# First message layer of a two-network graph kernel: squares by block, norms inside the build, one root chain in two parts, turns among the next products

## What was changed

The first layer of the fast path gets functions of its own on the three engines; the general path keeps the old code. ScalarE squares each block of sums when it is copied out, six of them during the build. TensorE adds the norms of 21 tiles after the first half of the last block's sums, the other four behind the first projection. The two root chains become one, over both sums side by side, run in two parts: for tiles 0 to 7 inside the projection loop, for the rest behind it. ScalarE does the scaled positive rows in place of VectorE. The turns use other banks: four groups stand among the projections, nine among the products of the next layer's first pass, which no longer waits for all of them. Two scratch tiles move. The old code of the general path is left out here.

```diff
         abs_w = parts[:, 3200:3200 + W_SLOTS * P].rearrange("p (s f) -> p s f", s=W_SLOTS)
-        diag_fits = parts[:, 4800:4800 + 7 * P].rearrange("p (n f) -> p n f", n=7)
+        abs_first = region1[:, 0:W_SLOTS * P].rearrange("p (s f) -> p s f", s=W_SLOTS)
+        diag_fits = region3[:, 0:7 * P].rearrange("p (n f) -> p n f", n=7)
         diag_fit = parts[:, 4800:4800 + P]
...
         LN_LATE = 10
+        ROW_PARTS = ((0, 8), (8, TILES))
+        TURN_LAG = 8
...
+            def first_layer():
+
+                v = nc.vector
+                dve.wait_ge(sums0_out, BLOCKS)
+                dve.sem_inc(blocks_out, BLOCKS)
+                dve.wait_ge(w2_ready, 8 * DMA)
+                factor, other, total = (tiny[:, k, :] for k in (1, 6, 7))
+                unit, length, scaled = (tiny[:, k, :] for k in (4, 5, 2))
+                dve.wait_ge(norm_ready, 1)
+                step(v.tensor_copy(total, psum[:, 7, BLOCK:BLOCK + TILES]))
+                inverse_norms(factor, other, total)
+                step(v.tensor_scalar(factor, factor, scales[:, 0:1], None, ALU.mult))
+                step(v.tensor_tensor(factor, factor, norm0, ALU.mult))
+
+                def unit_factors(n):
+
+                    t0, t1 = ROW_PARTS[n]
+                    both, inv, half = (tiny[:, k:k + 2, t0:t1] for k in (8, 4, 10))
+                    dve.wait_ge(ss_ready, n + 1)
+                    dve.wait_ge(h1_squared, t1)
+                    step(v.tensor_scalar(both, both, 1e-37, None, ALU.max))
+                    rsqrt(inv, both, half)
+                    step(v.tensor_scalar(unit[:, t0:t1], unit[:, t0:t1], 1e12, None, ALU.min))
+                    step(v.tensor_tensor(scaled[:, t0:t1], tiny[:, 8, t0:t1], unit[:, t0:t1], ALU.mult))
+                    step(v.tensor_tensor(scaled[:, t0:t1], scaled[:, t0:t1], length[:, t0:t1], ALU.mult))
+                    v.tensor_scalar(scaled[:, t0:t1], scaled[:, t0:t1], 1e12, UNIT_SCALE, ALU.min, ALU.mult).then_inc(rns_ready, 1)
+
+                def low_rows(t0, t1):
+
+                    for t in range(t0, t1):
+                        dve.wait_ge(hi1_ready, t + 1)
+                        v.scalar_tensor_tensor(parts1[:, t, 1, :], out0[:, t, :], scaled[:, t:t + 1], parts1[:, t, 0, :],
+                                               ALU.mult, ALU.subtract).then_inc(lo1_ready, 1)
+
+                for t in range(TILES):
+                    dve.wait_ge(proj_ready, t + 1)
+                    tmp = proj_tmp[:, t % 2, :]
+                    step(v.tensor_tensor(tmp, psum[:, t % 4, 256:512], bias0[:], ALU.add))
+                    v.scalar_tensor_tensor(out0[:, t, :], psum[:, t % 4, 0:256], factor[:, t:t + 1], tmp, ALU.mult, ALU.add).then_inc(proj_done, 1)
+                    if t > 0:
+                        positive_squares(t - 1)
+                    if t == ROW_PARTS[0][1] + 1:
+                        unit_factors(0)
+                positive_squares(TILES - 1)
+                low_rows(0, 4)
+                unit_factors(1)
+                low_rows(4, TILES)
+                norm1 = tiny[:, 3, :]
+                step(v.tensor_tensor(norm1, tiny[:, 9, :], length, ALU.mult))
+                step(v.tensor_tensor(norm1, norm1, unit, ALU.mult))
+                return norm1
...
-                dve.wait_ge(ss_ready, 1)
-                inverse_norms(tiny[:, 5, :], tiny[:, 6, :], tiny[:, 8, :])
-                dve.wait_ge(h1_squared, TILES)
-                norm1 = tiny[:, 3, :]
-                for _ in range(2):
-                    step(nc.vector.tensor_tensor(tiny[:, 9, :], tiny[:, 9, :], tiny[:, 5, :], ALU.mult))
-                inverse_norms(tiny[:, 4, :], norm1, tiny[:, 9, :])
-                nc.vector.tensor_scalar(tiny[:, 4, :], tiny[:, 4, :], UNIT_SCALE, None, ALU.mult).then_inc(rns_ready, 1)
-                dve.wait_ge(rns_ready, 1)
-                for g in range(len(GROUPS2) + 2):
-                    if g < len(GROUPS2):
-                        t0, n = GROUPS2[g]
-                        inv = tiny[:, 5, t0:t0 + n].rearrange("p (t o) -> p t o", o=1).broadcast_to((P, n, 256))
-                        nc.vector.scalar_tensor_tensor(out0[:, t0:t0 + n, :], out0[:, t0:t0 + n, :], 0.0, inv, ALU.max, ALU.mult
-                                                       ).then_inc(h1_ready, 1)
-                    if g >= 2:
-                        t0, n = GROUPS2[g - 2]
-                        for t in range(t0, t0 + n):
-                            dve.wait_ge(h1_ready, g - 1)
-                            dve.wait_ge(hi1_ready, t + 1)
-                            nc.vector.scalar_tensor_tensor(parts1[:, t, 1, :], out0[:, t, :], tiny[:, 4, t:t + 1], parts1[:, t, 0, :],
-                                                           ALU.mult, ALU.subtract).then_inc(lo1_ready, 1)
...
+                    norm1 = first_layer()
...
+            def sum_squares(b):
+
+                c0, c1 = b * BLOCK, (b + 1) * BLOCK if b < BLOCKS - 1 else PAD
+                act.wait_ge(sums0_out, b + 1)
+                nc.scalar.activation(squares[:, c0:c1], agg0t[:, c0:c1], ACT.Square).then_inc(sq_ready, 1)
+
             for q in range(PAIRS):
                 act.wait_ge(pair_done, q + 1)
                 nc.scalar.activation(adj_dests[:, :, 2 * WIN * q:2 * WIN * (q + 1)],
@@ -1745,6 +1805,8 @@
                 b, at = divmod(q - 2 * BATCH_PAIRS * BLOCK_BATCHES - FIRST_SUMS, BATCH_PAIRS * BLOCK_BATCHES)
                 if b >= 0 and at == 0:
                     first_sums(b)
+                if b >= 0 and at == 1:
+                    sum_squares(b)
...
-            nc.scalar.activation(squares, agg0t, ACT.Square).then_inc(sq_ready, 1)
...
+            def first_layer():
+
+                def unit_rows(t):
+
+                    nc.scalar.activation(out0[:, t, :], out0[:, t, :], ACT.Relu, scale=tiny[:, 4, t:t + 1]).then_inc(h1_ready, 1)
+                    act.wait_ge(h1_ready, t + 1)
+                    nc.scalar.activation(parts1[:, t, 0, :], out0[:, t, :], ACT.Copy, scale=tiny[:, 2, t:t + 1]).then_inc(hi1_ready, 1)
+
+                def turned_rows(g):
+
                     t0, n = GROUPS2[g]
                     act.wait_ge(h1_turned, g + 1)
                     nc.scalar.activation(h1t[:, :, t0 * P:(t0 + n) * P],
-                                         psum[:, g % 4, 0:2 * n * P].rearrange("p (m n) -> p m n", m=2), ACT.Copy).then_inc(h1t_ready, 1)
+                                         psum[:, 4 + g % 3, 0:2 * n * P].rearrange("p (m n) -> p m n", m=2), ACT.Copy).then_inc(h1t_ready, 1)
+
+                ahead = ROW_PARTS[0][1]
+                for t in range(TILES):
+                    act.wait_ge(proj_done, t + 1)
+                    last = nc.scalar.activation(junk0[:, t, :], out0[:, t, :], ACT.Square, accum_out=tiny[:, 8, t:t + 1])
+                    if t in (ahead - 1, TILES - 1):
+                        last.then_inc(ss_ready, 1)
+                    k = t - ahead - 3
+                    if 0 <= k < ahead:
+                        if k == 0:
+                            act.wait_ge(rns_ready, 1)
+                        unit_rows(k)
+                    g = t - ahead - 7
+                    if g >= 0 and g % 2 == 0 and g // 2 < ahead // 2:
+                        turned_rows(g // 2)
+                act.wait_ge(rns_ready, 2)
+                for t in range(ahead, TILES):
+                    unit_rows(t)
+                    if t % 2 and t > ahead + 1:
+                        turned_rows(t // 2 - 1)
+                for g in range((TILES - 1) // 2 - 1, len(GROUPS2)):
+                    turned_rows(g)
...
             with act.If(general < 1):
+                first_sums(BLOCKS - 1)
+                act.wait_ge(agg_zeroed, 1)
+                sum_squares(BLOCKS - 1)
+                first_layer()
...
+                    if between and half == 1:
+                        pe.wait_ge(h1t_ready, len(GROUPS2))
...
+                        if between and half == 0:
+                            between(t)
                     last.then_inc(agg_half, 1)
+
+            def sum_norms(t0, t1):
+
+                pe.wait_ge(sq_ready, min(BLOCKS, -(-t1 * P // BLOCK)))
+                for t in range(t0, t1):
+                    last = pe.matmul(psum[:, 7, BLOCK + t:BLOCK + t + 1], squares[:, t * P:(t + 1) * P], ones[:, 0:1], start=True, stop=True)
+                return last
...
             first_sums(BLOCKS - 1, 0, TILES)
+            pe.wait_ge(sums0_out, BLOCKS - 1)
+            sum_norms(0, 21)
...
+            def turn_rows_of(g):
+
+                t0, n = GROUPS2[g]
+                pe.wait_ge(h1_ready, t0 + n)
+                if g >= 3:
+                    pe.wait_ge(h1t_ready, g - 2)
+                for m in range(2):
+                    for t in range(t0, t0 + n):
+                        last = pe.transpose(psum[:, 4 + g % 3, (m * n + t - t0) * P:(m * n + t - t0 + 1) * P],
```

(134 more changed lines are left out.)

## What the kernel has to compute

```python
def _l2norm(v, eps=1e-12):
    n = jnp.linalg.norm(v, axis=-1, keepdims=True)
    return v / jnp.maximum(n, eps)

def _priv_conv(h, src, dst, n, Wl, bl, Wr, scale):
    xn = _l2norm(h)
    agg = jax.ops.segment_sum(xn[src], dst, num_segments=n)
    h_norm = jnp.linalg.norm(h, axis=-1, keepdims=True)
    out = _l2norm(agg) * h_norm * scale
    out = out @ Wl + bl + h @ Wr
    return _l2norm(out)
...
h = _priv_conv(x, src, dst, n, Wl0, bl0, Wr0, scale0)   # 128 -> 256
h = jax.nn.relu(h)
h = _priv_conv(h, src, dst, n, Wl1, bl1, Wr1, scale1)   # 256 -> 128
```

## The kernel as it stood

| what | value |
|---|---|
| median of 3 runs | 1255.6 us (1252.99 to 1256.32) |
| profiled execution: its own time | 1256.58 us |
| its span in the trace | 1254.4 us |
| TensorE busy (matmul) | 972.0 us, 77% |
| VectorE busy | 582.1 us, 46% |
| ScalarE busy | 401.3 us, 32% |
| chain that ended last, by engine | PE 50%, DVE 30% |

### One profiled run, no edit

One profiled execution on the slowest core, in us unless ns is written; L12 is line 12 of the kernel. 1 busy time (PEld: TensorE's weight loads), 2 busy tenths in 40 slices (PEclk: granted clock), 3 DMA queues, 4 the chain that ended last, 5 costly groups with the idle time before them and its releaser, 6 DMA issues.

```text
span 1254.4 us, 17955 instructions
## 1 busy us (share of the span) xinstructions
PE 972.0 (77%) x7383; PEld 638.9 (51%) x7383; DVE 582.1 (46%) x1637; ACT 401.3 (32%) x863; POOL 80.8 (6%) x102
## 2 busy tenths in 40 slices
PE   1258899889599999889699687577686485757896
PEld 1256666666355559855455563446444353433553
DVE  5799999929800014720320272435352553333212
ACT  2458888833500001630010240534103301120300
POOL 2100000000000000000000005230003300020000
PEclk9769999989599998689899689687798687779899
DMA  7400000052000000110000025262013200040001
GB/s 212 130 26 2 2 1 2 2 220 108 1 1 1 1 1 1 55 53 1 1 1 1 1 51 186 66 197 104 1 30 111 66 1 1 27 157 30 24 2 53
DMA packets 39636, 60.34 MB, mean 48 GB/s; under 512 B 3790, under 2 KB 30561, under 8 KB 39032
## 3 DMA queue, kind: packets, MB, share of 16 engines
q1 hardware_dynamic: 31042, 38.10, 9.0%
q0 software_dynamic: 4592, 17.86, 4.6%
q10 hardware_dynamic: 3910, 3.12, 1.0%
HBM read 33.01 MB, written 30.85 MB: 51 GB/s over the span
## 4 chain that ended last, share of the span: by engine, by line
PE 50%; DVE 30%; another core or an unknown queue 7%; ACT 7%; issue 2%; DMA 2%; POOL 0%; ACTq 0%; DVEq 0%; POOLq 0%; SPq 0%
PE psum L2555 22%; PE psum L2079 11%; DVE region L962 8%; DVE region L955 7%; PE psum L2330 2%; PE psum L2523 2%; DVE region L1409 2%; PE psum L2442 2%; PE psum L2406 1%; PE psum L2088 1%; PE psum L2397 1%; PE psum L2159 1%; DMA nodebuf<-in_x 1%; PE psum L2000 1%
## 5 line engine op out<-in xcount | busy, mean ns | idle before, releaser
L2555 PE MATMUL psum<-adj,region 128*128 128x448 fp8e4 x1050 | 201.5, 353 | 0.0
L2555 PEld LDWEIGHTS psum<-adj,region 128*128 128x128 f16 x1050 | 102.9, 98 | 93.5 <-issue 0.4
L2079 PE MATMUL psum<-adj,region 128*128 128x448 fp8e4 x700 | 135.0, 357 | 0.9 <-ACT region L1772 0.9
L2018 PE MATMUL psum<-region 128*128 128x200 bf16 (+2 forms) x1176 | 112.5, 231 | 29.0 <-DVE region L962 29.0
L2018 PEld LDWEIGHTS psum<-region 128*128 128x128 bf16 x1176 | 93.6, 99 | 67.1 <-DVE region L962 41.1
L1834 ACT ACTIVATE region<-psum 128x512 fp8e4<-128x512 f32 (+5 forms) x116 | 65.7, 602 | 124.1 <-PE psum L2465 40.9
L2079 PEld LDWEIGHTS psum<-adj,region 128*128 128x128 f16 x700 | 69.1, 99 | 66.8 <-issue 2.9
L962 DVE TENSOR_TENSOR region<-iota_key,region 128x1200 bf16<-128x1200 bf16 x147 | 102.4, 764 | 0.0
L1742 ACT ACTIVATE adj<-psum 128x400 fp8e4<-128x400 f32 x196 | 88.4, 511 | 28.0 <-PE psum L2022 27.9
L2555 PE MATMUL psum<-region 128*128 128x448 fp8e4 (+2 forms) x426 | 84.3, 360 | 13.5 <-DVE region L1595 13.5
L1409 DVE CAST region<-psum 128x512 fp8e4<-128x512 f32 (+2 forms) x87 | 47.4, 600 | 100.9 <-PE psum L2397 60.8
(11 more groups left out here) (336 smaller groups left out, 1267.0 us busy)
## 6 DMA issues: line engine op xcount, KB each, us to landing
adj_table<-adj SPq DMA_DIRECT2D x1, 10000.0 KB, 28.1
edge_table<-edges SPq DMA_DIRECT2D x1, 4656.0 KB
region<-dk_dram SPq DMA_DIRECT2D x2, 1568.0 KB, 7.9
adj_table<-region SPq DMA_DIRECT2D x1, 2704.0 KB, 10.6
half_table<-region SPq DMA_DIRECT2D x2, 832.0 KB, 6.3
node_table<-region SPq DMA_DIRECT2D x1, 1650.0 KB, 8.3
xs_dram<-nodebuf SPq DMA_DIRECT2D x1, 1600.0 KB, 6.7
nodebuf<-xs_dram SPq DMA_DIRECT2D x1, 1600.0 KB, 6.5
```

Of the source, the lines that this page charges most:

```text
L2018: pe.matmul(psum[:, q % BUILD_BANKS, i * KEYS + k0:i * KEYS + k1], hot_lo[:, r, c, j, :, i], hot_key[:, r, c, j, k0:k1, i], start=(n == 0) ...
L2079: last = pe.matmul(psum[:, b, 0:BLOCK], weight(t, k), adj[:, t * PAD + b * BLOCK:t * PAD + (b + 1) * BLOCK], start=(t == 0 and k == 0), st ...
L2555: last = pe.matmul(psum[:, b, 0:width], here[:, t, k, :], rows, start=(t == 0 and k == 0), stop=(t == n_src - 1 and k == 1))
```

## Expected

TensorE's second message product was taken to bound the stage, behind a line of engines taking turns. Starting 22 us earlier, less 8 for turns and about 1 for waits, gave 1242.5 us, 8 times in 10 between 1237 and 1248.

## On the chip

The edit saved 1.8% of the run time.

The changed kernel takes 1232.45 us (median of 8 runs, 1230.1 to 1237.47) against 1255.69 us before (8 runs, 1252.99 to 1257.3): a ratio of 0.9824, 95% interval 0.9805 to 0.9843.

A forecast was written before the change was run, and what follows sets the result against it.

The forecast's parts named there:

- the product starts about 22 us earlier: Stage ahead of TensorE's second message product: product starts near 318.5 in place of 340.7, 22 us earlier.
- The loop's own start: VectorE loop behind the norms and first root chain: starts near 284.5 in place of 286.8, a gain of 2.3 us.
- the loop with the root chain inside: VectorE loop ahead of the product: 30 us as before plus 3.4 us for a root chain of 16 steps.
- ScalarE never stalled TensorE: During the product: ScalarE needs about 1.2 us a tile, TensorE 1.54, so no stall.
- The early norms: Row norms: 21 of 25 tiles move ahead of the last block's second half, about 8.4 us of 9.96.
- 8 us given back for the turns, 1 us for waits: First half of the product: 34 of 50 transposes cost 8 us there, ScalarE and TensorE waits about 1.
- The forecast's strongest rival: Product's first 200 matmuls: half take 0.39 us at a lower clock, 20 us more, near 1262 us; slower given 0.04.
- That price: Start of the product: a cold start costs as before, 11 matmuls in 4.29 us.

## Looking back

### Why the prediction was right in direction and too small

**The main cause.** The next layer's product, 135 us of matmuls in a row, no longer waits until all rows of this layer are scaled, turned and copied. It starts as soon as the first tile of rows is split into its two parts, 63.65 us behind the first of the matmuls that end the matrix build in place of 86.98, and the rest of the rows is scaled and turned while it runs. The stage becomes 20.4 us shorter (221.97 to 201.56; in a second pair of profiles, of another execution of each kernel, 221.96 to 199.83, 22.1 us), of 23.2 in the median. With the turns put back ahead of the product, all else of the change left in, the stage took 222.08 us, as before, and the kernel 1252.06 us. With only the overlap built into the old kernel, it took 1246.27 us, its stage 9.7 us less.

**What the rest of the change is worth.** Without the overlap it moved nothing in the profiled stage (222.08 us against 221.97), since two effects cancel: the projection loop started 3.2 us earlier, but behind it ScalarE, which now scales the rows too, took 2.36 us for a turn group in place of 1.28, and the product started no earlier. The median was 4 us below that of the old kernel all the same (ratio 0.9968), and where these lie stays open. Together with the overlap the rest lets the product start another 10.4 us earlier (74.04 with the overlap alone, 63.65 with all), 3.9 of them ahead of the loop's first step and 6.5 behind it. Of the first part some is the early norms and small squares: undoing them moved the product's start from 63.65 to 66.71, by 3.1 us, all of it ahead of the loop, where two executions of the changed kernel differ by 1.7. The second part belongs to the root chain in two parts, eight tiles scaled before the loop ends, and ScalarE's share of the scaling together; they were not separated.

**Forecast: the product starts about 22 us earlier.** It did, by 23.3 us in the first pair of profiles and 26.0 in the second. From the loop's first step to the product it is 20.2 us less in both pairs (53.9 to 33.75), where the forecast's sum has 19.9. The loop's own start came 3.1 and 5.8 us earlier, 2.3 forecast, in a stretch where two executions of one kernel differ by 1.0 and 1.7. So the terms of this sum held but for the norms: the loop with the root chain inside took 33.2 us from its first step to the first low row (285.50 to 318.70), against 30 + 3.4 forecast, and ScalarE never stalled TensorE (busy for all 20.00 us between 325 and 345). The early norms were sized at 8.4 us, from 50 norms at a granted clock of 0.55, and took 4.58, at 1.00. The matmuls ahead of them were slower in the first pair, the bound matmuls and the first half block 3.08 and 7.69 us against 2.68 and 6.43 before the change. In the second pair it is the other way round (2.68 and 6.43 after, 3.11 and 7.66 before), so the change does not set it.

**Forecast: 8 us given back for the turns, 1 us for waits. This step failed.** The product became 2.9 us longer (135.00 to 137.91), 3.9 in the second pair (133.97 to 137.85). The forecast had priced a transpose at 11.8 / 50 = 0.236 us, from a stretch where TensorE did nothing but turn and wait. There the granted clock was 0.60 of full speed on average, between its two levels of 1.2 and 2.4 GHz. In the product TensorE is already at the upper level and no operand is late. Busy time by engine in a stretch (us, busy and count of PE, PEld, DVE, ACT, POOL, then the clock, the DMA share and GB/s); the turns before the change, then the product with the turns in it:

```profile
324.10:340.70 16.60, 11.82 (x50) 8.39 (x50) 16.60 (x38) 16.24 (x38) 0.00 (x0) 0.60 0.00 0
```
```profile
325.00:345.00 20.00, 20.00 (x115) 11.33 (x113) 5.54 (x13) 12.15 (x26) 0.00 (x0) 1.00 0.00 1
```

Four transposes took 0.44 us there, 0.109 each: 34 of them are 3.7 us, not 8. Doing them twice added 3.8 us to the product. The old price was too high for two reasons, and the clock is one. Before the change a group alone between waits took 0.63 us at 1.00 and 1.09 us at 0.50 (start, duration, then the idle time before and its releaser):

```profile
331.06 0.63 PE L2204 MATMUL psum<-ident,region 128*128 128x128 f32 x4 [0.77 <-ACT region L1772]
332.45 1.09 PE L2204 MATMUL psum<-ident,region 128*128 128x128 f32 x4 [0.77 <-ACT region L1772]
```

The other is that each group stood between waits: in the product the next matmul starts 0.44 us behind a group's start, before the group has ended. The error of this step, 9 forecast against 2.9 to 3.9, is 5 to 6 us of the 10 that the forecast fell short; the earlier start is 1 to 4 more.

**The forecast's strongest rival**, a product broken by turns that falls to the lower clock and costs 20 us, did not come: the clock stayed at 1.00 from 325 us on. Only the first 56 matmuls were slow, 12.38 us where 56 of 0.189 (3.03 / 16) would be 10.6. That price stood in the forecast, and the old kernel paid it too, 4.29 us for its first 11, which would be 2.1. It is not paid in every execution: with the early norms and small squares undone the same 56 took 10.75 us, with the clock at 1.00.

**What stays open.** Between the product's end and the end of the run the first two profiles differ by 4.8 us. Of these 3.1 are the second layer's row norms and what hangs on them, which came out as fast in another execution of the old kernel (24.11 us to the first row update, against 24.16). The other 1.8, and 1.9 in the second pair, lie spread over 750 us of work that the change leaves alone; whether the change has a part in them, the runs don't tell. Ahead of the stage the sign changes: the build ended 1.85 us later after the change in the first pair of profiles (255.60 against 253.75) and 0.83 earlier in the second (254.78 against 255.61).

### What to carry to other kernels

Before pricing small work that moves into a dense run of matmuls, look at the stretch its old duration is read from, at its clock and at its gaps: a price taken where TensorE starts and stops holds for that stretch only. When a long product follows a stage that ends tile by tile, look first for the one wait on the last tile. Here the shorter chains ahead of that wait paid only once the wait was gone: until then most of what they saved went into the work that the change had moved to ScalarE.

### What the runs showed of the hardware that was not expected

A group of four f32 transposes of 128x128 took 1.11 us where it stood alone between waits, at a granted clock of 0.50. Among matmuls at 1.00 it took 0.60 us, and as the next matmul starts before it has ended, it adds 0.44 us to the chain: 2.5 times less. The clock makes up a factor of 1.7 of this (1.09 against 0.63 us, both alone between waits, in the kernel before), the overlap with the work behind the rest. TensorE in the kernel with the turns put back ahead of the product, and its busy time there; then a group in the product of the changed kernel (start, duration, then the idle time before and its releaser):

```profile
327.85 1.11 PE L2311 MATMUL psum<-ident,region 128*128 128x128 f32 x4 [1.25 <-ACT region L1843]
```
```profile
322.00:342.30 20.30, 9.61 (x34) 6.01 (x34) 9.99 (x24) 19.64 (x43) 0.00 (x0) 0.50 0.00 0
```
```profile
331.46 0.60 PE L2311 MATMUL psum<-ident,region 128*128 128x128 f32 x4
331.90 3.19 PE L2189 MATMUL psum<-adj,region 128*128 128x448 fp8e4 x16
```

The Trainium skill, page "TensorE: Matmul & The Clock Gate", section "Part 4: PE-mode transpose", says that transposes do not bring the engine to its full clock, as they don't count as busy in the same way. One trace here agrees, with 0.50 in the stretch above, where TensorE did transposes only. The trace of the kernel before does not: after 11.70 us without work TensorE did sixteen transposes in 3.71 us at 0.50, and then, with transposes as its only work, the clock rose: two groups, from 329.67 and 331.06 us, ran at 1.00, and the next at 0.50 again. In a second execution of that kernel it stayed at 0.50 through all 50. And 34 transposes among 200 matmuls do not bring the clock down: it stayed at 1.00.

Matmuls with a single column, the row norms, show the same spread: 42 in 4.58 us (0.109 each) in the changed kernel, at a clock of 1.00, and 50 in 10.84 us (0.217 each) in the kernel with the early norms undone, where the clock was 0.60 between 268.8 and 283.3 us. In the second layer they follow a stretch at 1.00, and the clock falls while they run, at another point in each execution: 7.87 us at 0.67 and 5.74 us at 0.94 on average, in two executions of the kernel before. A difference of 3 us between two single profiles there is no finding.
